# Router logits by token: x as the stationary operand, eight moving columns

## The chip, the cores and the metric

The kernel runs on all 8 cores of one Trainium2 chip (trn2). Each core computes 16 of the 128 sequences, with no exchange between cores. The time is that of the slowest core, in microseconds of the device.

## What is computed

Four residual layers over x (128 sequences of 64 tokens, 256 features): an attention (L0) with a key and value from null_kv, a cosine attention (L1) with a bias from a small network over positions, a mixture of experts (L2), and an attention (L3) like L0. The change lies in the router of L2:

```python
logits_h = x @ wt.T                      # tokens x 8 experts
logits_g = jnp.repeat(g @ wg.T, s, axis=0)
scores = jax.nn.softmax((logits_h + logits_g) / 2)
topk_w, topk_idx = jax.lax.top_k(scores, 2)     # weights normalised to sum 1
gp = _leaky(jnp.einsum('th,ehm->etm', x, w_gate))
up = jnp.einsum('th,ehm->etm', x, w_up)
y_all = jnp.einsum('etm,emh->eth', gp * up, w_down)
y = sum of the two chosen y_all, weighted, + the shared expert
```

## The kernel before

A core's 1,024 tokens are two groups of 512; a group is four tiles of 128 tokens. Attention works in units (layer, group) and in a unit tile by tile. TensorE, ScalarE (ACT), VectorE (DVE) and GpSimd (POOL) each have their own program, in an order written by hand, and meet in semaphores.

Precise products with fp32r operands are made in three passes: each operand is split into a high and a low part, and high x high, high x low and low x high are summed in one PSUM bank (`passes`). For every group of the experts a "front" (`front(g, i)`, on PE and on ACT) makes ready what the experts need:

- i = 0 and 1: x of the group is transposed into `proj_ps` (L894) (for group 0, step 1 into `pair_ps`), ACT copies it to the high part of `xT` (L1271), DVE subtracts to get the low part (`front_low`, L1947).
- i = 2: the logits. `wtT`, the router's weights, is the stationary operand, padded with zeros from 8 to 128 columns, and xT with 512 tokens the moving one. Two K-chunks times three passes are six products (L901). The result has experts as rows and tokens as columns, and ACT copies it to `logitsT` (L1273).
- i = 3: four transposes (L904) bring the logits into token order; DVE adds the logits of the condition (`route_logits`, L1954).
- i = 4: the routing weights, three bf16 parts, are transposed (L908) once DVE has done the softmax, the ranks and the split of the weights (`rank_experts`, `route`, up to L1987), and ACT copies them (L1275).

For group 0 the front lies in the last tile of L1 and in the head of `experts()`: on PE the logits, half of an output projection of an attention tile (L812), the transposes of the logits, the transposes of the last probabilities (L776, which wait for POOL's L1451), the rest of the projection, then the first expert products (L938). On DVE `route_logits(0)` follows the last sums of the softmax (L1870, L1873). For group 1 the front is spread over the chunks of group 0's experts: step i = 1, 2, 3 stands behind the down products (L968) of chunk 4, 5, 6 (`FRONT_AT`), and DVE's `route_logits(1)` lies at chunk 6. A chunk is one of the eight experts or one of two halves of the shared one.

In the setup PE warms up (L621), transposes the condition's and router's weights (L633 to L636), transposes normalised x of group 0 (L701), makes the condition's logits (L642), warms up again and starts the kv and q products of L0 (L724). L642 waits for `router_ready`, which DVE gives at the end of `router_operands`: two small copies, four multiplications by zero that clear `wtT` (L1587), and the two real parts of it (L1590, L1591). Behind these lie DVE's low parts of the kv and q weights (L1641) and of xT (L1780).

`front_free` and `front_done` count the front's steps, `FRONT` of them to a group.

Of the kernel before, what the change touches and what calls it, by code (L numbers as in the profile page):

```python
# [9 lines left out]
P = 128  # L10
D = 256
KC = D // P
# [13 lines left out]
E = 8  # L26
# [13 lines left out]
F32 = mybir.dt.float32  # L40
# [4 lines left out]
ALU = mybir.AluOpType  # L45
# [108 lines left out]
    return SPLITS.index((what, pair)) + 1  # L154


FRONT = 5
FRONT_AT = [3, 4, 5, 6]
ROUTE_AT = 7
AFTER_AT = [6, 7]  # L160

# [34 lines left out]
def program(nc, a, out):  # L196
    ctx = ExitStack()
    with ctx:
# [84 lines left out]
            return {"x": rstd[:, TPG:2 * TPG], "rest": rstd[:, 1:TPG], "pos": rstd[:, 0:1], "null": krn[:, 0:1], "k": krn[:, :]}[kind]  # L283


        wtT = split("wtT", [P, KC, P])
        lower = sb("lower", [P, E, E])
        cond_logits = sb("cond_logits", [P, NT, E])
        selE = sb("selE", [P, E, P], BF16)
# [35 lines left out]
        expert_weights = ((gate_parts, w_gate), (s_gate_parts, s_gate), (s_up_parts, s_up), (s_down_parts, s_down))  # L325
        act = [qT[:, 1, n, :] for n in range(2)]
        hid = [qT[:, 1, 2 + n, :] for n in range(2)]
        logitsT = sq[:, 0, :]


        tmp = late_w["wo"].rearrange("p c n -> p (c n)")
# [284 lines left out]
        def _(pe):  # L616
# [260 lines left out]
            def front(g, i):  # L877

                par, x, bank = g % 2, group(g) if g < NG else xn, front_bank(g, i)

                pe.wait_ge(proj_free[0], (STEPS_BEFORE[MOE_AFTER] + 1) // 2)
                pe.wait_ge(proj_free[1], STEPS_BEFORE[MOE_AFTER] // 2)
                if i == 2:
                    pe.wait_ge(xT_high, KC * (MOE_AFTER + g + 1))
                    pe.wait_ge(front_free, g * FRONT + (KC if g else 1))
                elif g or i > KC:
                    pe.wait_ge(front_free, g * FRONT + i)
                if i < KC:
                    if g < NG:
                        pe.wait_ge(x_done, MOE_AFTER - NG + g + 1)  # L890
                    else:
                        pe.wait_ge(xn_ready, MOE_AFTER + 1)
                    for t in range(TPG):
                        last = nc.tensor.transpose(bank[:, t * P:(t + 1) * P], x[:, t, i * P:(i + 1) * P], ident[:, :])  # L894
                elif i == 2:
                    products = passes(wtT, xT_parts[par])
                    steps = [(w[:, k, :], b[:, k, :]) for n in (0, 2, 1) for w, b in products[n:n + 1] for k in range(KC)]
                    for n, (lhsT, rhs) in enumerate(steps):
                        if n == 2 * KC:
                            pe.wait_ge(front_free, g * FRONT + KC)  # L900
                        last = nc.tensor.matmul(proj_ps[:, :], lhsT, rhs, start=(n == 0), stop=(n == len(steps) - 1))  # L901
                elif i == 3:
                    for t in range(TPG):
                        last = nc.tensor.transpose(proj_ps[:, t * P:(t + 1) * P], logitsT[:, t * P:(t + 1) * P], ident[:, :])  # L904
                else:
                    pe.wait_ge(w3_ready, g + 1)
                    for t in range(TPG):
                        last = nc.tensor.transpose(proj_ps[:, :].bitcast(BF16)[0:3 * E, t * P:(t + 1) * P],  # L908
                                                   w3[:, t, :], identb[:, :])
                last.then_inc(front_done, 1)  # L910
# [61 lines left out]
            def experts():  # L972

                end = MOE_TILES
                front(0, 2)
                out_projection(end - 2, 0)
                front(0, 3)
                probs_transposed(end - 1, 0)
                out_projection(end - 2, 1)
                probs_transposed(end - 1, 1)  # L980
                gate_up(0, 0, [0])
                values(end - 1)
                gate_up(0, 0, [1])
                gate_up(0, 1, [0])
                front(0, 4)
                out_projection(end - 1, 0)
                weight_rows(0, 0)
                out_projection(end - 1, 1)
                gate_up(0, 1, [1])
                for g in range(NG):  # L990
                    for c in range(NCH):

                        chunk = g * NCH + c
                        if g and c == 0:

                            gate_up(g, c, [0])
                            front(g, FRONT - 1)
                            gate_up(g, c, [1])
                        elif chunk >= 2:
                            gate_up(g, c)  # L1000
                        if g + 1 < NG and c == FRONT_AT[0] + 1:
                            front(g + 1, 0)
                        if chunk and c < E:
                            weight_rows(g, c)
                        if chunk >= 2:
                            down(*divmod(chunk - 2, NCH))
                        if c in FRONT_AT[1:] and g + 1 < NG:
                            front(g + 1, FRONT_AT.index(c))
                        if c in AFTER_AT and g == NG - 1:
                            front(NG, AFTER_AT.index(c))  # L1010
                item(MOE_AFTER, *items_of(MOE_AFTER)[0])
                for c in (NCH - 2, NCH - 1):
                    down(NG - 1, c)
# [28 lines left out]
        def _(sa):  # L1042
# [221 lines left out]
                        normalised_x(u + 1, [n - NP // 2 + 1])  # L1264

            def front(g, i):
                if i == 3:
                    return
                sa.wait_ge(front_done, g * FRONT + i + 1)
                if i < KC:  # L1270
                    nc.scalar.activation(xT_parts[g % 2][0][:, i, :], front_bank(g, i), ACT.Copy).then_inc(xT_high, 1)  # L1271
                elif i == 2:
                    nc.scalar.activation(logitsT, proj_ps[:, :], ACT.Copy).then_inc(front_free, 1)  # L1273
                else:
                    nc.scalar.activation(w3T[g % 2][0:3 * E], proj_ps[:, :].bitcast(BF16)[0:3 * E, 0:GW], ACT.Copy  # L1275
                                         ).then_inc(front_free, 1)
# [21 lines left out]

            def experts():
                end = MOE_TILES  # L1300
                front(0, 2)
                take_probs(end - 1, 0)
                router_exp(0)
                take_probs(end - 1, 1)
                take_y(end - 2)
                leaky(0, 0)
                for b in range(SEQ):
                    take_out(end - 1, b)
                leaky(0, 1)
                front(0, 4)  # L1310
                take_y(end - 1)
                for g in range(NG):
                    for c in range(NCH):
                        if g or c > 1:
                            leaky(g, c)
                        if g == 0 and 4 <= c < 7:
                            for k in range(KC):
                                split_high(c - 3, k)
                        if g + 1 < NG:
                            if c in FRONT_AT:  # L1320
                                front(g + 1, FRONT_AT.index(c))
                            if c == NCH - 1:
                                front(g + 1, FRONT - 1)
                            if c == ROUTE_AT:
                                router_exp(g + 1)
                        if g == NG - 1 and c == 4:
                            normalised_x(MOE_AFTER)
                            for k in range(KC):
                                prepare("L3", "kv", k)
                        if g == NG - 1 and c in AFTER_AT:  # L1330
                            front(NG, AFTER_AT.index(c))
                        if g == NG - 1 and c >= E:
                            prepare("L3", "q", c - E)
                        round_hidden(g, c)
# [219 lines left out]
        def _(ve):  # L1554
# [26 lines left out]
            def router_operands():  # L1581
                ve.wait_ge(setup_pe, 1)
                nc.vector.tensor_copy(condT, y_ps[0:G64, 0:B])
                nc.vector.tensor_copy(wgT, y_ps[0:G64, P:P + E])
                for part in wtT:
                    for k in range(KC):
                        last = ts(part[:, k, :], ident[:, :], 0.0, None, ALU.mult)  # L1587
                linked(last)
                src = y_ps[:, 2 * P:2 * P + KC * E].rearrange("p (k e) -> p k e", k=KC)
                linked(nc.vector.tensor_copy(wtT[0][:, :, 0:E], src))  # L1590
                tt(wtT[1][:, :, 0:E], src, wtT[0][:, :, 0:E].bitcast(F32), ALU.subtract).then_inc(router_ready, 1)  # L1591

            def take_router_logits():
                ve.wait_ge(setup_pe, 2)
# [353 lines left out]
                   ).then_inc(front_free, 1)  # L1948

            def route_logits(g):  # L1950
                ve.wait_ge(front_done, g * FRONT + 4)
                if g == 0:
                    ve.wait_ge(lgt_landed, 16 * SEQ)
                tt(lg, proj_ps[:, :].rearrange("p (t n) -> p t n", t=TPG)[:, :, 0:E], cond_logits[:, g * TPG:(g + 1) * TPG, :],  # L1954
                   ALU.add).then_inc(front_free, 1)
                ve.wait_ge(front_free, g * FRONT + 4)
                linked(nc.vector.tensor_reduce(lmax, lg, AX_X, ALU.max))
                tt(lg, lg, lmax.to_broadcast([P, TPG, E]), ALU.subtract).then_inc(lg_ready, 1)

# [158 lines left out]
```

## Time and profile before

| what | us |
|---|---|
| median of three runs | 425.18 (424.14 to 450.24) |
| the profiled execution | 425.57 |
| its span on the slowest core (4) | 423.8 |
| spans of the cores | 418.3 to 423.8 |
| PE busy, slowest core | 382.4 (90%) |
| DVE busy | 283.5 (67%) |
| ACT busy | 213.7 (50%) |
| POOL busy | 175.9 (42%) |

The profile is of one execution and of its slowest core, except where another core is named. Busy time of PE is that of matmuls, whose ends are modelled; PEld is the load of a stationary operand. The share of the chain that ended last is 60% PE, 19% DVE, 6% issue, 5% ACT and 5% POOL. A single figure for a stage tells less than its timeline: which wait ends last there.

### The profile page before, as it was taken

The page shows a single profiled execution, that of the slowest core. Times are in us where ns is not written, and L with a number is a line of the kernel's source. Part 1 is how long each engine was busy: PE and PEld are TensorE (multiplying, and loading weights), DVE is VectorE, ACT ScalarE, POOL GpSimd, SP SyncE. Part 2 cuts the span into 40 slices and gives each one's busy share as a digit, 9 for nine tenths or more (in the row PEclk, how much of TensorE's full clock was granted, in tenths as well). Part 3 has the DMA queues.
Part 4 walks back from the last instruction along what each step waited for, and adds up shares of the span by engine and source line. Part 5 has one row for each costly group of instructions (what it writes and reads, how often), then busy time and mean ns, then how long its engine had stood idle before and what let it go on. Part 6 is the DMA issues. An engine that isn't in the chain of part 4 may idle for free.

```text
span 423.8 us, 9334 instructions; the slowest of 8 cores (418.3 to 423.8 us)
## 1 busy us (share of the span) xinstructions
PE 382.4 (90%) x3662; PEld 293.7 (69%) x3670; DVE 283.5 (67%) x636; ACT 213.7 (50%) x390; POOL 175.9 (42%) x256
## 2 busy tenths in 40 slices
PE   4598999999799887998898899999999989999984
PEld 4476766766577565766666688888888767767762
DVE  2636879999726899429878776766556343568763
ACT  1467475657244545865564325322525475665651
POOL 4646455656501565304773632200000213668851
PEclk9799999999898998999999999999999999999999
DMA  6650300230000008400000019000000000000020
GB/s 158 143 163 3 124 2 3 59 107 0 2 2 2 2 2 233 140 2 3 2 2 0 2 6 248 22 2 0 2 0 2 0 2 2 2 2 2 2 76 25
DMA packets 24788, 16.40 MB, mean 39 GB/s; under 512 B 10896, under 2 KB 23976, under 8 KB 24744
## 3 DMA queue, kind: packets, MB, share of 16 engines
q1 hardware_dynamic: 24744, 15.80, 14.2%
q8 instruction: 29, 0.48, 0.5%
q14 instruction: 15, 0.12, 0.1%
HBM read 14.74 MB, written 1.06 MB: 37 GB/s over the span
## 4 chain that ended last, share of the span: by engine, by line
PE 60%; DVE 19%; issue 6%; ACT 5%; POOL 5%; DMA 2%; SPq 1%; ACTq 0%; DVEq 0%; POOLq 0%
PE y_ps L812 10%; PE proj_ps L724 8%; PE pair_ps L724 8%; PE scores_ps L938 6%; PE pv_ps L968 4%; PE prT_ps L776 3%; PE y_ps L968 3%; PE pv_ps L938 3%; DVE sc L1856 3%; PE prT_ps L938 3%; PE pv_ps L793 3%; DVE den L1870 3%; POOL pr L1451 2%; ACT oT L1149 2%; DMA wo_late<-in_L_cond_wg 2%
## 5 line engine op out<-in xcount | busy, mean ns | idle before, releaser
L1442 POOL TENSOR_TENSOR sc<-sc,mx 128x520 f32<-128x520 f32 x48 | 51.2, 1067 | 103.0 <-DVE mx L1860 102.8
L812 PE MATMUL y_ps<-wo_late,oT 128*128 128x256 f32 x240 | 61.0, 390 | 3.2 <-ACT oT L1149 2.5
L1175 ACT ACTIVATE prT<-prT_ps 128x512 f32<-128x512 f32 x48 | 28.6, 596 | 67.9 <-PE prT_ps L776 67.9
L1451 POOL TENSOR_TENSOR pr<-sc,rc 128x512 f32<-128x512 f32 x48 | 51.5, 1073 | 0.0
L812 PEld LDWEIGHTS y_ps<-wo_late,oT 128*128 128x128 f32 x240 | 43.2, 194 | 9.2 <-ACT oT L1149 3.8
L776 PE MATMUL prT_ps<-ident,pr 128*128 128x128 f32 x192 | 30.9, 285 | 11.4 <-POOL pr L1451 11.4
L1870 DVE TENSOR_REDUCE den<-sc 128x8 f32<-128x520 f32 x48 | 32.8, 683 | 10.6 <-ACT sc L1170 10.6
L776 PEld LDWEIGHTS prT_ps<-ident,pr 128*128 128x128 f32 x192 | 22.3, 144 | 21.7 <-POOL pr L1451 15.6
L1860 DVE TENSOR_REDUCE mx<-sc 128x8 f32<-128x520 f32 x48 | 33.3, 694 | 5.1 <-DVE sc L1856 0.5
L1856 DVE TENSOR_TENSOR sc<-scores_ps,bias_late 128x512 f32<-128x512 f32 x32 | 22.0, 689 | 21.2 <-PE scores_ps L764 20.6
L812 PE MATMUL y_ps<-wo_early,oT 128*128 128x256 f32 x128 | 33.5, 399 | 1.1 <-ACT oT L1149 1.0
L1170 ACT ACTIVATE sc<-sc 128x520 f32<-128x520 f32 x48 | 30.4, 633 | 5.7 <-POOL sc L1442 5.5
L1459 POOL TENSOR_TENSOR rstd<-rs_in,minus_half 128x4 f32<-128x4 f32 (+2 forms) x12 | 10.1, 840 | 55.3 <-DVE rs_in L1692 45.1
L764 PEld LDWEIGHTS scores_ps<-kT,qT 64*64 64x64 f32 x1536 | 26.8, 135 | 6.7 <-issue 5.1
L812 PEld LDWEIGHTS y_ps<-wo_early,oT 128*128 128x128 f32 x128 | 23.8, 199 | 5.8 <-ACT oT L1149 1.0
L1125 ACT ACTIVATE qT<-pair_ps 128x512 f32<-128x512 f32 x28 | 16.7, 598 | 21.3 <-PE pair_ps L724 21.2
L764 PE MATMUL scores_ps<-kT,qT 64*64 64x64 f32 x1536 | 26.7, 218 | 0.0
L793 PE MATMUL pv_ps<-prT,vv 64*64 64x512 f32 x192 | 26.1, 615 | 0.1
L1297 ACT ACTIVATE hid_high<-qT 128x512 fp32r<-128x512 f32 x20 | 12.6, 630 | 26.9 <-PE y_ps L968 18.7
L1149 ACT ACTIVATE oT<-pv_ps,vectors_late 128x512 f32<-128x512 f32 x32 | 20.3, 684 | 6.6 <-PE pv_ps L793 6.4
L2007 DVE TENSOR_TENSOR hid_low<-qT,hid_high 128x512 fp32r<-128x512 f32 x20 | 15.2, 762 | 8.8 <-ACT hid_high L1297 8.6
L724 PE MATMUL pair_ps<-xT_even_high,wq_high 128*128 128x512 f32 x56 | 19.2, 424 | 1.2 <-ACT qT L1125 1.2
(363 smaller groups left out, 903.3 us busy)
## 6 DMA issues: line engine op xcount, KB each, us to landing
wq_landing<-in_L_cond_Wq SPq DMA_DIRECT2D x3, 1024.0 KB, 8.5
X<-in_x SPq DMA_DIRECT2D x4, 256.0 KB, 6.2
wo_early<-in_L_cond_Wo SPq DMA_DIRECT2D x1, 1024.0 KB, 9.2
wo_late<-in_L_cond_Wout SPq DMA_DIRECT2D x1, 1024.0 KB, 10.0
wo_early<-in_L_cond_w_down SPq DMA_DIRECT2D x1, 1024.0 KB, 7.0
wq_landing<-in_L_cond_w_gate SPq DMA_DIRECT2D x2, 512.0 KB, 9.4
qT<-in_L_cond_w_up SPq DMA_DIRECT2D x2, 512.0 KB, 8.8
wo_late<-in_L_cond_Wo SPq DMA_DIRECT2D x1, 1024.0 KB, 6.9
```

What stands on the lines that cost most here:

```text
L724: last = nc.tensor.matmul(out_bank, lhsT, rhs, start=(i == 0), stop=(i == len(steps) - 1))
L764: last = nc.tensor.matmul(scores_ps[b * S:(b + 1) * S, s * NP + n, :], qT[rows_of, par, n, t * P + b * S:t * P + (b + 1) * S], kT[rows_of, ...
L776: last = nc.tensor.transpose(prT_ps[:, n, :], pr[:, half * NP // 2 + n].rearrange("p s j -> p (s j)"), ident[:, :])
L793: last = nc.tensor.matmul(pv_ps[r * DH:(r + 1) * DH, b], vv[s * S:(s + 1) * S, u % 2, t, b, :], prT[s * S:(s + 1) * S, :, b * S:(b + 1) * ...
L812: last = nc.tensor.matmul(y_bank(tile), oT[:, tile % 2, n, :], w["wo"][:, n, :], start=(n == 0), stop=(n == NP - 1))
L938: last = nc.tensor.matmul(bank, lhsT, rhs, start=(n == 0), stop=(n == len(steps) - 1))
L1170: nc.scalar.activation(sc_of(tile)[:, heads, :], sc_of(tile)[:, heads, :], ACT.Exp).then_inc(exp_done, 1)
L1442: nc.gpsimd.tensor_tensor(sc_of(tile)[:, heads, :], sc_of(tile)[:, heads, :], mx[:, heads].unsqueeze(2).to_broadcast([P, HALF, S + 1]), AL ...
L1451: nc.gpsimd.tensor_tensor(pr[:, :, half, :], sc_of(tile)[:, heads, 0:S], rc[:, heads].unsqueeze(2).to_broadcast([P, HALF, S]), ALU.mult).t ...
L1856: tt(sc_of(tile)[:, heads, 0:S], scores_ps[:, heads, :], bias[:, heads, :], ALU.add).then_inc(scores_used, 1)
L1860: nc.vector.tensor_reduce(mx[:, heads], sc_of(tile)[:, heads, :], AX_X, ALU.max).then_inc(max_ready, 1)
L1870: own.add(nc.vector.tensor_reduce(den[:, heads], sc_of(tile)[:, heads, :], AX_X, ALU.add))
```

## The change

The logits are made tile by tile: the high or low part of x of 128 tokens is the stationary operand, and `wtT`, now with its 8 real columns only, the moving one. A tile takes six products, a group 24. They leave the logits in `proj_ps` in the place where the transposes put them before. Step i = 3 goes, with ACT's copy, `logitsT` and DVE's four clearing multiplications; the front has four steps. The order of the passes (high x high, low weights, low x) and the wait for the low part of x ahead of the last pass stay.

```diff
-FRONT = 5
-FRONT_AT = [3, 4, 5, 6]
+FRONT = 4
+FRONT_AT = [3, 4, 5]
@@
-        wtT = split("wtT", [P, KC, P])
+        wtT = split("wtT", [P, KC, E])
@@ PE, front
                 elif i == 2:
-                    products = passes(wtT, xT_parts[par])
-                    steps = [(w[:, k, :], b[:, k, :]) for n in (0, 2, 1) for w, b in products[n:n + 1] for k in range(KC)]
-                    for n, (lhsT, rhs) in enumerate(steps):
-                        if n == 2 * KC:
-                            pe.wait_ge(front_free, g * FRONT + KC)
-                        last = nc.tensor.matmul(proj_ps[:, :], lhsT, rhs, start=(n == 0), stop=(n == len(steps) - 1))
-                elif i == 3:
                     for t in range(TPG):
-                        last = nc.tensor.transpose(proj_ps[:, t * P:(t + 1) * P], logitsT[:, t * P:(t + 1) * P], ident[:, :])
+                        tokens = [part[:, :, t * P:(t + 1) * P] for part in xT_parts[par]]
+                        products = passes(wtT, tokens)
+                        steps = [(x[:, k, :], w[:, k, :]) for n in (0, 2, 1) for w, x in products[n:n + 1] for k in range(KC)]
+                        for n, (lhsT, rhs) in enumerate(steps):
+                            if t == 0 and n == 2 * KC:
+                                pe.wait_ge(front_free, g * FRONT + KC)
+                            last = nc.tensor.matmul(proj_ps[:, t * P:t * P + E], lhsT, rhs, start=(n == 0), stop=(n == len(steps) - 1))
@@ PE, experts
-                front(0, 3)
...
-                front(0, 4)
+                front(0, FRONT - 1)
@@ ACT, front and experts
-                elif i == 2:
-                    nc.scalar.activation(logitsT, proj_ps[:, :], ACT.Copy).then_inc(front_free, 1)
...
-                front(0, 2)
@@ DVE, router_operands
-                for part in wtT:
-                    for k in range(KC):
-                        last = ts(part[:, k, :], ident[:, :], 0.0, None, ALU.mult)
-                linked(last)
...
@@ DVE, route_logits
-                ve.wait_ge(front_done, g * FRONT + 4)
+                ve.wait_ge(front_done, g * FRONT + KC + 1)
```

## Rows read from the trace of the kernel before

**Rows 1.** Spans and clock of the cores: us from first to last instruction, mean clock

```profile
core 1: 421.9 us, clock 0.982
...
core 4: 423.8 us, clock 0.980
...
core 6: 422.5 us, clock 0.980
```

**Rows 2.** The chain that ended last, group 0's front: start, us, what

```profile
222.94 1.62 PE proj_ps L901 x6
...
236.95 0.19 DVE w L1987
```

**Rows 3.** Timeline of the same stretch: start, us, engine, line, idle before

```profile
222.91 0.30 PEld L901 LDWEIGHTS proj_ps<-xT_even_high,wtT_high 128*128 128x128 f32 x2 [1.07 <-issue]
...
224.40 1.89 PE L812 MATMUL y_ps<-wo_late,oT 128*128 128x256 f32 x8
...
225.97 0.20 DVE L1873 RECIPROCAL rc<-den 128x8 f32<-128x8 f32 x1
...
226.88 0.19 DVE L1954 TENSOR_TENSOR xn<-proj_ps,cond_logits 128x32 f32<-128x32 f32 x1 [0.70 <-PE proj_ps L904]
...
227.63 0.66 PE L776 MATMUL prT_ps<-ident,pr 128*128 128x128 f32 x4 [0.85 <-POOL pr L1451]
...
237.27 0.38 PE L908 MATMUL proj_ps<-identb,w 128*24 128x128 bf16 x4 [1.04 <-DVE w L1987]
```

**Rows 4.** The chain that ended last, in group 0's experts with group 1's front

```profile
246.91 0.72 PE y_ps L968 x6
...
262.07 1.40 PE proj_ps L901 x6
...
267.93 0.44 PE proj_ps L904 x4
```

**Rows 5.** Timeline of the setup, core 4

```profile
12.69 3.64 POOL L1364 TENSOR_SCALAR_AFFINE_SELECT selE<-selE 128x1024 bf16<-128x1024 bf16 x3
...
14.00 1.23 DVE L1587 TENSOR_SCALAR wtT_high<-ident 128x128 fp32r<-128x128 f32 x2
...
14.78 0.86 PE L701 MATMUL pair_ps<-ident,xn 128*128 128x128 f32 x4
...
15.16 1.24 DVE L1587 TENSOR_SCALAR wtT_low<-ident 128x128 fp32r<-128x128 f32 x2
...
16.87 0.22 PE L642 MATMUL y_ps<-wo_late 64*16 64x8 f32 x2 [1.24 <-DVE wtT_low L1591]
```

**Rows 6.** Instructions of L901: duration ns min/median/max, first and last start us

```profile
L901 PEld LDWEIGHTS proj_ps<-xT_even_high,wtT_low x2: 187/188/188, 223.3 to 223.5; 128*128 128x128 f32 x2
```

**Rows 7.** Timeline of the loads in L1's late projections

```profile
114.55 0.55 PEld L739 LDWEIGHTS y_ps<-pair_ones,sq 128*64 128x64 f32 x16 [0.36 <-issue]
```

**Rows 8.** Instructions of L1587: duration ns min/median/max

```profile
L1587 DVE TENSOR_SCALAR wtT_low<-ident x2: 210/658/1106, 15.2 to 15.3; 128x128 fp32r<-128x128 f32 x2
```

**Rows 9.** The chain that ended last, the kv product of L0 on core 4

```profile
19.09 2.56 PE proj_ps L724 x6
```

**Rows 10.** Core 4 by stretch: us, busy PE, PEld, DVE, ACT, POOL, clock, DMA

```profile
18.40:21.80 3.40, 3.40 (x11) 2.80 (x10) 2.95 (x4) 0.11 (x1) 0.32 (x1) 0.50 0.83 155
```

**Rows 11.** Core 3 by stretch, the same columns

```profile
14.40:18.40 4.00, 3.85 (x15) 3.43 (x16) 3.97 (x9) 1.68 (x3) 1.73 (x4) 0.57 0.96 132
18.40:21.80 3.40, 3.15 (x16) 2.38 (x15) 1.72 (x6) 2.30 (x4) 0.00 (x0) 1.00 0.77 177
```

**Rows 12.** Timeline of core 6, the condition's logits

```profile
15.78 0.22 PE L642 MATMUL y_ps<-wo_late 64*16 64x8 f32 x2 [0.29 <-DVE wtT_low L1591]
```

**Rows 13.** Timeline of core 1, the same product (no idle time before it)

```profile
16.11 0.22 PE L642 MATMUL y_ps<-wo_late 64*16 64x8 f32 x2
```

**Rows 14.** Core 4 by stretch around the end of L1's late projections, columns as before

```profile
127.00:131.10 4.10, 3.46 (x119) 2.92 (x117) 0.88 (x5) 3.18 (x7) 0.00 (x0) 0.99 0.00 0
...
131.10:134.50 3.40, 3.40 (x20) 2.65 (x10) 2.99 (x11) 0.00 (x0) 0.00 (x0) 0.51 0.02 5
```

More of the change, by code:

```diff
@@ L327, in program @@
         hid = [qT[:, 1, 2 + n, :] for n in range(2)]
-        logitsT = sq[:, 0, :]
         tmp = late_w["wo"].rearrange("p c n -> p (c n)")
@@ L1266, in front @@
             def front(g, i):
-                if i == 3:
+                if i == KC:
                     return
@@ L1309, in experts @@
                 leaky(0, 1)
-                front(0, 4)
+                front(0, FRONT - 1)
                 take_y(end - 1)
@@ L1584, in router_operands @@
                 nc.vector.tensor_copy(wgT, y_ps[0:G64, P:P + E])
-                for part in wtT:
-                    for k in range(KC):
-                        last = ts(part[:, k, :], ident[:, :], 0.0, None, ALU.mult)
-                linked(last)
                 src = y_ps[:, 2 * P:2 * P + KC * E].rearrange("p (k e) -> p k e", k=KC)
-                linked(nc.vector.tensor_copy(wtT[0][:, :, 0:E], src))
-                tt(wtT[1][:, :, 0:E], src, wtT[0][:, :, 0:E].bitcast(F32), ALU.subtract).then_inc(router_ready, 1)
+                linked(nc.vector.tensor_copy(wtT[0][:, :, :], src))
+                tt(wtT[1][:, :, :], src, wtT[0][:, :, :].bitcast(F32), ALU.subtract).then_inc(router_ready, 1)
             def take_router_logits():
@@ L1955, in route_logits @@
                    ALU.add).then_inc(front_free, 1)
-                ve.wait_ge(front_free, g * FRONT + 4)
+                ve.wait_ge(front_free, g * FRONT + KC + 1)
                 linked(nc.vector.tensor_reduce(lmax, lg, AX_X, ALU.max))
```

## Prediction

> **What bounds the kernel now.** I read the spans of the cores first. The kernel lasts as long as its slowest core, here core 4 with 423.8 us; core 6 lies 1.3 us behind and core 1 1.9 us, so what helps core 4 alone is worth at most 1.3 us [rows 1]. Then I followed the chain that ended last through the places that the edit touches.
>
> The first is group 0, ahead of the experts. The chain enters the six logits products (L901) at 222.94 and later stays on DVE's routing arithmetic until L1987 ends at 237.14 [rows 2]. The reader is to see in the timeline that TensorE is not the bound here: it waits 0.85 us for POOL's probabilities ahead of 227.63, and 1.04 us for L1987 ahead of L908. DVE in turn had ended its reciprocal at 226.17 and sat idle 0.70 us for the transposes of L904 [rows 3].
>
> The second is group 1, in the middle of the experts. In this stretch the chain is TensorE, piece after piece: L901 takes 1.40 us at 262.07, L904 0.44 us at 267.93 [rows 4]. Nothing hides a microsecond more on TensorE there.
>
> The third is the setup. On core 4 DVE fills the padded router weights with zeros (L1587, four times 128x128) from 14.00 to 16.40 and only then writes the real columns, on which L642 waits; TensorE had ended its transposes (L701) at 15.64 and starts L642 at 16.87 [rows 5].
>
> **The change, group 0.** Removed are a copy of 128x512 on ACT (L1273) and four transposes. Six products with 512 moving columns become 24 with eight, each behind its own load of 128 fp32r columns. No row shows such a product, so its pace p is bounded. The nearest row is the start of L901 itself: two loads with nothing between them take 0.30 us together, and one lasts 0.188, so the second starts 0.11 us after the first [rows 3, 6]. From below: 16 loads of 64 columns in plain f32 take 0.55 us, 0.034 us each, or 0.069 for twice the columns [rows 7]. From above: no overlap, the full 0.188 us [rows 6]. Six down products with the same kind of load and 256 moving columns take 0.72 us, 0.12 each, a nearer ceiling if eight columns cost no more than 256 [rows 4]. I take p = 0.11: the load is the longer part and hides the eight columns. 24 products are then 2.64 us, with 1.65 and 4.5 us at the ends.
>
> The Trainium skill ("TensorE: Matmul & The Clock Gate", section "Back-to-back issue gap") gives about 81 ns for a sustained pair of load and product with 128 columns. By it the 24 would take an estimated 1.9 us. The two loads of L901 stand 0.11 us apart, so I stay with the row.
>
> The logits start at 222.94 and are there at about 225.6, before DVE is free at 226.17. The addition no longer waits 0.70 us; allowing for the last product's way to PSUM I count 0.6. All of DVE's work up to L1987 moves with it, the exponential on ACT in between having slack. L908 waited 1.04 us for L1987, so TensorE takes the whole 0.6, and POOL's weight splits, which wait for the same value, move too. What hides the longer products: the output projection of 1.89 us (L812) ends at 227.5, and the next instruction waited for POOL until 227.6 anyway [rows 3]. This cover is nearly used up: each 0.01 us more of p costs 0.24 us, first of the 1.04 us before L908. Group 0: -0.6 us (between -0.7 and 0 for p up to 0.135).
>
> **The change, group 1.** 2.64 instead of 1.40 + 0.44 us on an engine without gaps: +0.8 us. With p = 0.069 it is -0.2, with 0.12 +1.0, with 0.188 +2.7. ACT's copy goes and with it its wait in front of the rounding of a hidden block, for which TensorE did not wait: worth nothing. DVE's addition at chunk 6 keeps its place in DVE's order. Both groups: +0.2 us.
>
> **The change, setup.** Four DVE instructions go, 2.3 us on core 4 up to L1590. They last 0.21 us at best and 1.1 us at worst [rows 8]; the long ones lie beside POOL's selects (L1364) [rows 5]. Router weights are ready at about 14.5, so L642 follows the transposes at 15.6 instead of 16.87: -1.27 us. L642 and the warm-up took 2.2 us up to the kv product at 19.09 [rows 9]; it now starts at 17.8, the low part of x, on DVE behind the zeros, being earlier by as much.
>
> The Trainium skill ("SBUF — State Buffer", section on the shared port pair) says that DVE and GpSimd lock one port pair for a whole instruction. The 1.1 us against 0.21 us agrees. By it a later DVE operation could inherit such a block here, which I put at about 0.2 us on the path and leave out of the sum.
>
> There is a second part. On core 4 the granted clock is 0.50 (1.2 GHz) through 18.4 to 21.8; on core 3, where TensorE had been busy 3.85 of the 4.0 us before, it is 1.00 (2.4 GHz) there [rows 10, 11]. Six products with 512 columns take 2.56 us at the low level and 1.40 at the high one [rows 4, 9]. If the closed gap brings core 4 what core 3 has, kv runs 0.6 us at the low level and the rest at the high one and ends at 19.5 instead of 21.65: -2.2 us on core 4, with 1.27 as the lower bound. POOL's bias work starts from a DVE value behind kv and moves too.
>
> The other cores have less to gain: on core 6 the wait before L642 is 0.29 us [rows 12], on core 1 there is none [rows 13]. Spans by this part: core 4 421.6 to 422.5, core 6 422.2, core 1 421.9. The slowest falls from 423.8 to about 422.2, -1.6 us.
>
> **Sum.** The profiled execution took 425.57 us, 1.8 us outside its span. 425.57 - 1.6 - 0.6 + 0.8 = 424.2 us. It lies 0.4 us above the median of 425.18; from the median the same sum gives 423.8. I predict **424.0 us**, 0.3% less.
>
> **Rivals.**
> - *The setup's gain does not reach the end.* Which core is slowest depends on when its first data land and where its clock falls. If core 6 or 1 takes one low stretch more, only the experts' +0.2 remains: 425.4 us. For it: they are within 1.9 us [rows 1]. Against it: the core that sets the end was the one with the long gap. Chance 0.25.
> - *The clock falls behind the small products* (the one on the slow side). In a stretch with products of two moving columns (L739) and of 64 (L764) TensorE was busy 3.46 of 4.1 us, and the next 3.4 us were granted 0.51 [rows 14]. Against it: the 2.6 us of small products stand between dense ones. Such a stretch costs half its length, 1.7 us, in group 1 in full: 425.7 us, and 427 if group 0 is struck too. It decides as soon as it strikes once in group 1. Chance 0.12.
> - *A product costs the whole load*, 0.188 us: group 1 +2.7; group 0's logits end at 227.4, 1.2 us after DVE is free, +1.2 where the forecast had -0.6. 425.57 - 1.6 + 1.2 + 2.7 = 427.9 us. The 0.30 us for two loads speaks against it. Chance 0.06.
> - *The pace is 0.07 us and core 6 gets its clock back sooner too*: 425.57 - 1.9 - 0.7 - 0.2, about 422.8 us. Chance 0.15.
> - The forecast: 0.42, alone 423.2 to 424.9 us.
>
> **Range.** 422.0 to 426.5 leaves out the dearest rival and the upper end of the clock's. "Faster" and "slower" mean 2%, 8.5 us, about what a measurement of this kernel tells from no change; no case comes near: faster 0.01, same 0.98, slower 0.01.
>
> **What would show it.** 24 logits products in about 2.6 us in both groups; no DVE wait before the addition in group 0, and L908 0.6 us earlier, still behind a wait for DVE; in group 1 the expert product behind the logits 1.2 us later and 0.44 us won back at chunk 6; L642 directly behind L701 on every core, and the clock at 1.00 from 18.4 us on core 4. I am wrong if the 24 need over 3 us or under 2, if the clock falls in the experts, or if the slowest core ends last for a stretch that the change does not touch.

## The result, and the profile after

The changed kernel takes 430.11 us (median of 4, 428.73 to 430.61), beside 424.66 us for the kernel before: a ratio of 1.013, with a 95% interval of 1.0101 to 1.0158. That is within 2%, as forecast, but it is 6 us above the 424.0 us predicted and outside the range, which ended at 426.5. The profiled execution took 430.23 us. Ratios, here and below, are taken over executions in the chip's faster state alone and differ by up to 0.2% from the quotient of the medians printed beside them.

Spans and mean granted clocks of four cores, as in [rows 1]:

```profile
core 0: 427.1 us, clock 0.968
...
core 3: 421.4 us, clock 0.987
core 4: 422.6 us, clock 0.979
...
core 6: 428.5 us, clock 0.964
```

Core 4, the slowest before at 423.8 us, is now below 423. Core 3 has hardly moved (422.0 before). Core 6 went from 422.5 to 428.5 and core 0 from 418.3 to 427.1, so this is not one longer piece that every core shares. Of core 0's 8.8 us, 3.4 lie ahead of its first logits product (217.35 us before, 220.73 now): its clock had one low stretch up to there before and has four now. Such stretches come and go between executions, so single cores are compared below from one mark of the experts to the next.

On core 6 the chain that ended last runs through both groups' logits. Columns: start us, us, what.

```profile
222.15 3.71 PE proj_ps L902 x24
225.86 3.62 PE y_ps L811 x8
229.48 0.85 PE prT_ps L775 x4
...
262.93 2.93 PE proj_ps L902 x24
265.87 2.77 PE scores_ps L936 x6
268.63 2.56 PE prT_ps L936 x6
271.19 0.45 PE pair_ps L946
...
273.20 1.41 PE scores_ps L936 x6
```

The 24 products take 3.71 and 2.93 us, where 2.64 were forecast. What comes behind them is dense work that the change does not touch, and it takes about twice its time: six products with 512 columns last 2.77 us at 265.87 and 1.41 at 273.20; the output projection lasts 3.62 us where it lasted 1.89 before [rows 3]. The busy times of the same core by stretch say why. Columns: stretch and its length, busy us (instructions) of PE, PEld, DVE, ACT and POOL, granted clock, DMA share, GB/s.

```profile
219.00:222.40 3.40, 3.18 (x25) 2.02 (x23) 2.19 (x4) 2.91 (x6) 2.11 (x3) 1.00 0.00 0
222.40:225.80 3.40, 3.40 (x24) 3.39 (x24) 2.84 (x9) 1.86 (x4) 1.88 (x5) 0.74 0.00 0
225.80:229.00 3.20, 3.20 (x9) 2.57 (x9) 2.98 (x5) 0.00 (x0) 1.66 (x2) 0.50 0.00 0
...
261.70:265.00 3.30, 3.30 (x32) 3.30 (x30) 2.42 (x5) 0.63 (x1) 1.63 (x5) 1.00 0.88 130
265.00:268.40 3.40, 3.40 (x11) 2.85 (x11) 0.00 (x0) 0.00 (x0) 3.11 (x3) 0.50 0.65 225
268.40:271.80 3.40, 3.40 (x10) 2.37 (x9) 0.50 (x1) 1.21 (x3) 0.84 (x1) 0.50 0.00 0
271.80:275.20 3.40, 3.40 (x22) 2.99 (x21) 2.71 (x8) 1.19 (x3) 0.00 (x0) 1.00 0.01 2
```

TensorE's clock falls to 0.50 (1.2 GHz) while the last of the small products run, at 224.0 and 265.0 us, though TensorE was busy for every moment of the 3.30 us before 265.00. It stays down for 6.8 us in each of the two places on this core. Half of 13.6 us would be 6.8, but less reaches the end. Three starts on core 6 measure it: the first logits product, and the transposes of the routing weights of either group (L908 before, L906 now). Before:

```profile
221.63 0.70 PE L901 MATMUL proj_ps<-xT_even_high,wtT_high 128*128 128x512 f32 x2 [0.22 <-DVE xT_even_low L1947]
...
235.96 0.38 PE L908 MATMUL proj_ps<-identb,w 128*24 128x128 bf16 x4 [1.04 <-DVE w L1987]
...
281.33 0.39 PE L908 MATMUL proj_ps<-identb,w 128*24 128x128 bf16 x4
```

After:

```profile
222.15 0.36 PE L902 MATMUL proj_ps<-wtT_high,xT_even_high 128*128 128x8 f32 x2 [0.22 <-DVE xT_even_low L1937]
...
238.18 0.39 PE L906 MATMUL proj_ps<-identb,w 128*24 128x128 bf16 x4
...
287.46 0.39 PE L906 MATMUL proj_ps<-identb,w 128*24 128x128 bf16 x4
```

The same two distances on all cores, by how long the clock was low there:

| us | first logits product to group 0's transposes | from there to group 1's |
|---|---|---|
| before, all cores | 14.33 | 45.37 |
| after, clock high | 14.23 (cores 2, 3) | 46.18 (cores 4, 5, 7) |
| after, low for 3.4 us | 14.36 (cores 4, 5) | 47.70 (cores 2, 3) |
| after, low for 6.8 us | 16.03 (cores 0, 1, 6, 7) | 49.28 (cores 0, 1, 6) |

In group 1, where nothing hides a microsecond of TensorE, a stretch of 3.4 us costs 1.5 us and one of 6.8 us costs 3.1. In group 0, where the transposes waited 1.04 us for DVE, the short stretch costs 0.13 us and the long one 1.8. The clock's share on core 6 is thus 1.8 + 3.1 = 4.9 us.

The Trainium skill ("TensorE: Matmul & The Clock Gate", section on the HAM clock gate) says that the gate is set by how busy TensorE has been of late. Here it was busy throughout, by the profile's count, and fell all the same; the measurement decides.

Before the change no core has a low stretch between 193 and 418 us. Now all eight have: six near 223 us and five near 264 us, three of them (0, 1 and 6) in both. The next section counts them for every kernel, by the granted clock of each core in its one profiled execution.

### The profile page after: what moved, and what is told of

Its sections match the earlier page's. It is cut to its first block, busy times and chain, and to the rows that moved or that the text cites. A ratio compares the mean times of both kernels' runs of the same rounds, so it can differ in the third digit from the quotient of the medians.

```text
span 428.5 us, 9382 instructions; the slowest of 8 cores (421.4 to 428.5 us)
## 1 busy us (share of the span) xinstructions
PE 391.1 (91%) x3690; PEld 302.1 (70%) x3698; DVE 280.3 (65%) x632; ACT 212.6 (50%) x388; POOL 175.8 (41%) x256
## 4 chain that ended last, share of the span: by engine, by line
PE 64%; DVE 16%; issue 6%; ACT 5%; POOL 4%; DMA 1%; SPq 1%; ACTq 0%; DVEq 0%; POOLq 0%
PE y_ps L811 12%; PE pair_ps L723 8%; PE proj_ps L723 8%; PE scores_ps L936 7%; PE pv_ps L966 4%; PE prT_ps L936 4%; PE prT_ps L775 4%; PE y_ps L966 3%; PE pv_ps L936 3%; PE pv_ps L792 3%; DVE sc L1846 3%; DVE den L1860 3%; POOL pr L1445 2%; ACT oT L1146 2%; PE scores_ps L763 2%
## 5 line engine op out<-in xcount | busy, mean ns | idle before, releaser
L811 PE MATMUL y_ps<-wo_late,oT 128*128 128x256 f32 x240 | 63.9, 404 | 3.2 <-ACT oT L1146 2.2
L811 PEld LDWEIGHTS y_ps<-wo_late,oT 128*128 128x128 f32 x240 | 44.9, 201 | 9.7 <-ACT oT L1146 3.4
L723 PE MATMUL pair_ps<-xT_even_high,wq_low 128*128 128x512 f32 x56 | 18.1, 404 | 2.3 <-DVE wq_low L1631 2.3
```

Of the source, the lines that this page charges most:

```text
L723: last = nc.tensor.matmul(out_bank, lhsT, rhs, start=(i == 0), stop=(i == len(steps) - 1))
L811: last = nc.tensor.matmul(y_bank(tile), oT[:, tile % 2, n, :], w["wo"][:, n, :], start=(n == 0), stop=(n == NP - 1))
```

## The experiments

The theory was now that the granted clock falls because the 24 products stream few columns through TensorE, and that this alone makes the kernel slower. Its rivals were these: the number of loads of the stationary operand, the used part of the array, the removed pad and its clearing in the setup, and a lengthened path in group 0.

| kernel | stationary, moving columns | low near 223 (cores) | low near 264 (cores) | ratio [95%] |
|---|---|---|---|---|
| before | 128, 512 | 0 | 0 | 1 |
| after | 128, 8 | 6 | 5 | 1.013 [1.010, 1.016] |
| logits alone | 128, 8 | 8 | 3 | 1.012 [1.008, 1.015] |
| 32 columns | 128, 32 | 8 | 1 | 1.002 [1.001, 1.004] |
| 64 columns | 128, 64 | 4 | 0 | 0.998 [0.996, 1.001] |
| 128 columns | 128, 128 | 0 | 0 | 1.000 [0.999, 1.001] |
| spread | 128, 8 | 5 | 0 | 1.006 [1.004, 1.009] |
| narrow stationary | 8, 512 | 0 | 0 | 1.003 [1.001, 1.004] |
| zeros early | 128, 512 | 0 | 0 | 0.998 [0.997, 1.000] |

**The two halves apart.** First the setup alone: the kernel before, with its clearing put ahead of the wait for TensorE.

```diff
+                ve.wait_ge(const_ready, 1)
+                for part in wtT:
+                    for k in range(KC):
+                        last = ts(part[:, k, :], ident[:, :], 0.0, None, ALU.mult)
+                linked(last)
                 ve.wait_ge(setup_pe, 1)
```

> The kernel before, with the four clearing multiplications of the router weights moved ahead of DVE's wait for the transposed weights: the setup part of the change alone, the logits as before. Theory 1 (the small products lower TensorE's clock in the experts): no low stretch between 215 and 300 us on any core, a span of the slowest core 0.5 to 1.6 us shorter than before, 423.0 to 424.2 us in all. Theory 2 (the shorter setup moves all work against the clock's changes, and that brought the low stretches): low stretches in the experts here too, and a time of 427 us or more.

Measured: 423.57 us (n = 10) beside 424.13, ratio 0.9984 [0.9971, 0.9997]. The edit is worth about 0.7 us; it gains, but less than half of the 1.6 forecast. It is not quite the setup of the change: the clearing is moved here and gone there, and this turns out to matter ("The same stream, fewer stationary columns").

Then the logits alone: the after kernel with the padded `wtT` and the clearing back in its old place, the product still reading eight columns.

```diff
-        wtT = split("wtT", [P, KC, E])
+        wtT = split("wtT", [P, KC, P])
-                        steps = [(x[:, k, :], w[:, k, :]) ...
+                        steps = [(x[:, k, :], w[:, k, 0:E]) ...
```

> The changed kernel with the clearing multiplications put back in their old place (weights padded, only 8 columns moved): the logits part alone. Theory 1: low stretches behind the 24 products at about 223 and 264 us on most cores, 1.7 to 3.4 us lost for each, 429 to 431 us. Theory 2: no low stretch in the experts, about 425.5 us (0.8 us for the longer products).

Measured: 428.38 us (n = 4) beside 424.13, ratio 1.0117 [1.0083, 1.015], a little under the 429 to 431 us expected. Nearly all of the loss is in the logits. Core 4 around group 1's (columns as above):

```profile
259.00:262.40 3.40, 3.40 (x32) 3.40 (x32) 3.37 (x4) 0.63 (x1) 3.05 (x5) 1.00 0.85 271
262.40:265.80 3.40, 3.40 (x12) 2.92 (x12) 2.34 (x2) 0.00 (x0) 1.66 (x2) 0.51 0.06 20
265.80:269.20 3.40, 3.40 (x10) 2.31 (x10) 0.39 (x1) 1.21 (x3) 0.00 (x0) 0.50 0.00 0
```

**The same loads, more columns.** The same 24 products read the pad's zeros as well: `n` moving columns, with n = 128, 64 and 32. Loads, order and waits are those of the after kernel; `wtT` keeps its pad, cleared early as in the first experiment.

```diff
-                        steps = [(x[:, k, :], w[:, k, :]) ...
+                        steps = [(x[:, k, :], w[:, k, 0:n]) ...
-                            last = nc.tensor.matmul(proj_ps[:, t * P:t * P + E], lhsT, rhs, ...
+                            last = nc.tensor.matmul(proj_ps[:, t * P:t * P + n], lhsT, rhs, ...
```

> The changed kernel, but each of the 24 products moves 128 columns (8 real ones and 120 of zeros, cleared ahead of the wait) instead of 8. Loads and their number are the same, so is the pace of about 0.115 us a product. Theory 1a (what counts is how little TensorE's array is streamed through): no or far fewer low stretches in the experts, about 424.5 us. Theory 1b (what counts is the chain of reloads, whatever is moved): the same low stretches as in the changed kernel, about 430 us.

Measured: 424.34 us (n = 11) beside 424.13, ratio 1.0001 [0.999, 1.0011]. With sixteen times the columns the loss of 1.3% is gone. About 1 us of it is not the clock's, as the narrow kernel below shows. The products themselves cost next to nothing more, 2.63 us in the chain of core 3 where eight columns took 2.58, and core 4 keeps its clock where the kernel with eight columns lost it:

```profile
259.96 2.63 PE proj_ps L902 x24
```

```profile
255.00:258.40 3.40, 3.40 (x28) 3.05 (x27) 3.13 (x7) 1.37 (x4) 1.60 (x5) 1.00 0.98 160
258.40:261.80 3.40, 3.40 (x24) 3.04 (x24) 1.84 (x1) 0.27 (x1) 3.11 (x3) 1.00 0.59 200
```

> As the run with 128 moving columns, with 64 (8 real, 56 of zeros). The pace stays at 0.115 us. If what counts is how much is streamed through the array, this lies between: either no low stretch in the experts and 424.3 us as with 128, or some, and 425 to 428 us. If only very few columns matter, it is as 128.

Measured: 424.36 us (n = 10) beside 424.19, ratio 0.9984 [0.9956, 1.0012]. Four cores have one stretch of 3.4 us at group 0, none at group 1.

> As the runs with 64 and 128 moving columns, with 32 (8 real, 24 of zeros), same loads and pace. Theory (what lowers the clock is how few columns are streamed in a stretch of load-bound products): somewhere between 8 and 64 the low stretches in the experts must begin. With 32 either none on any core and 424.3 us, then the bound lies between 8 and 32, or some cores show them and the time is 425 to 429 us, then between 32 and 64. Rival (the zeros beyond column 8 or the setup without clearing in the path made the difference, not the number of columns): as with 64, whatever the number; this run cannot refute it alone if it is at 424.3.

Measured: 425.23 us (n = 10) beside 423.86, ratio 1.0023 [1.0007, 1.0039]: low stretches at group 0 on all eight cores, at group 1 on one. From 128 down to 8 columns the stretches grow in number and then in length. The time follows late, since a stretch of 3.4 us in group 0 costs little: with 64 columns the first logits product and the transposes are 14.37 us apart on the four cores that have one, and 14.23 on the four that have none. Only core 5 of the kernel with 32 columns has a long one there, and it takes 16.03.

**The same stream, fewer stationary columns.** Logits by expert as before, but `wtT` has only its eight real columns, so six products load 8 columns and stream 512.

```diff
-        wtT = split("wtT", [P, KC, P])
+        wtT = split("wtT", [P, KC, E])
-                        last = nc.tensor.matmul(proj_ps[:, :], lhsT, rhs, ...
+                        last = nc.tensor.matmul(proj_ps[0:E, :], lhsT, rhs, ...
```

> The kernel before with unpadded weights: 8 stationary columns, 512 moving ones, six products, the logits in 8 rows, the copy and the transposes of 8 rows only, no clearing. Theory 1a: products of 512 moving columns keep the clock at its high level though only 8 of 128 columns of the array are used; 423.0 to 424.2 us, the gain of the setup plus 0.2 to 0.4 us for shorter transposes. Rival (the used part of the array counts): low stretches behind L901 as in the changed kernel, 427 us or more.

Measured: 425.06 us (n = 10) beside 424.13, ratio 1.0025 [1.0012, 1.0038]. No core falls in the experts, with a sixteenth of the array's columns in use. Core 2's chain has the products at their old pace ([rows 4]: 1.40 and 0.44):

```profile
260.90 1.39 PE proj_ps L901 x6
...
266.75 0.34 PE proj_ps L904 x4
```

The used part of the array is thus not what the clock follows here. The total was a miss for me: this kernel has no clearing at all and should have matched the first experiment, but it is 1.5 us above it. It loses the time ahead of the experts, since its two distances there are those of the kernel before (14.34 and 45.38). Seven of its eight cores have a low stretch near 188 us, where that kernel has one near 157 us on all eight; why is open.

The traces show one cause that the changed kernel shares. In L1's attention DVE's addition to X now starts behind POOL's multiplication of the probabilities, and beside it. Core 3 of the changed kernel:

```profile
135.66 1.04 POOL L1445 TENSOR_TENSOR pr<-sc,rc 128x512 f32<-128x512 f32 x1
...
135.90 1.09 DVE L1736 SCALAR_TENSOR_TENSOR X<-y_sb,rstd,X 128x256 f32<-128x256 f32 x1 [0.35 <-issue]
```

The same two on core 3 before, where DVE is first:

```profile
138.70 0.48 DVE L1746 SCALAR_TENSOR_TENSOR X<-y_sb,rstd,X 128x256 f32<-128x256 f32 x1
...
138.83 1.25 POOL L1451 TENSOR_TENSOR pr<-sc,rc 128x512 f32<-128x512 f32 x1
```

DVE sits idle for 0.35 us and then takes 1.09 us instead of 0.48: 1.0 us lost in all. It is so on all eight cores of the three kernels in which DVE's four clearing instructions are gone (the changed one, the narrow one with 1.10 to 1.34 us, and the spread one below). It is so on no core of the kernel before, of the first two experiments or of the one with 128 columns. Why DVE idles there is open, and no run takes this meeting away alone, so what it costs at the end is argued and not shown.

**The same products, spread.** The after kernel, but group 1's 24 go in four runs of six, with dense expert products between them (the first six at their old place, the next two runs behind either half of the next chunk's gate and up products, the last behind the down products that follow). Group 0's stay together.

```diff
+                        elif chunk == 6:
+                            gate_up(g, c, [0])
+                            front(1, 2, [1])
+                            gate_up(g, c, [1])
+                            front(1, 2, [2])
...
+                        if chunk == 6:
+                            front(1, 2, [3])
```

> The changed kernel with group 1's 24 small products cut into four runs of six (0.7 us each) with dense products between them; group 0 as in the change. Theory (a long stretch of small products lowers the clock): the low stretches near 264 us go or become rare, those near 223 us stay; about 426 to 428 us, between the change and before. Rival (any such products near each other do it, or the loads): low stretches near 264 us as often as in the change, 428 to 430 us.

Measured: 427.42 us (n = 9) beside 424.19, ratio 1.0063 [1.0038, 1.0088]. The stretches near 264 are gone on every core; those near 223, where nothing was changed, stay. Core 2:

```profile
224.50:227.90 3.40, 3.40 (x14) 3.13 (x15) 2.60 (x8) 0.51 (x1) 2.90 (x6) 0.50 0.00 0
...
262.00:265.40 3.40, 3.40 (x27) 3.14 (x25) 3.13 (x5) 0.63 (x1) 2.57 (x5) 1.00 0.73 122
265.40:268.80 3.40, 3.40 (x25) 3.10 (x24) 1.88 (x3) 1.21 (x3) 2.92 (x3) 1.00 0.67 227
```

The number of loads is the same as in the after kernel, so their number does not bring the clock down; that they stand close together does not either, as they do so with 128 columns. What is left is the unbroken run of them with little streamed between.

**Group 0's 0.6 us.** With 128 columns the clock holds and group 0 should still have won its 0.6 us. Yet L906 (L908 before) starts 14.24 us behind the first logits product, where it was 14.33: 0.1 us won. In the after kernel's timeline of core 3, which kept its clock there (start, us, engine, what, and in brackets the wait and who ended it):

```profile
221.55 0.18 DVE L1944 TENSOR_TENSOR xn<-proj_ps,cond_logits 128x32 f32<-128x32 f32 x1
...
222.10 3.73 DVE L1656 TENSOR_TENSOR wq_low<-wq_landing,wq_high 128x1024 fp32r<-128x1024 f32 x2
...
223.05 1.71 POOL L1461 TENSOR_TENSOR X<-X,y_sb 128x256 f32<-128x256 f32 x1
...
232.63 0.38 PE L906 MATMUL proj_ps<-identb,w 128*24 128x128 bf16 x4 [1.04 <-DVE w L1977]
```

The same two operations in the kernel before, on core 4:

```profile
227.53 0.73 POOL L1467 TENSOR_TENSOR X<-X,y_sb 128x256 f32<-128x256 f32 x1
...
227.55 2.93 DVE L1666 TENSOR_TENSOR wq_low<-wq_landing,wq_high 128x1024 fp32r<-128x1024 f32 x2
```

DVE's split of weights takes 3.73 us instead of 2.93, POOL's addition 1.71 instead of 0.73. From the addition to the transposes of the weights it is 11.08 us now and was 10.39 [rows 3]. The eight cores with 128 columns show the same: 3.7 and 1.7 us, and 11.1. The next kernel (128 columns) puts DVE's statistics of y, which wait for POOL's addition, ahead of that split, so that the two no longer meet.

```diff
-                split_low(0)
                 y_stats(last, 1, 1, True)
+                split_low(0)
```

> The run with 128 moving columns, with one DVE step moved: in front of the split of the gate weights (two operations of 128x1024) stand the statistics of the attention tile that came behind it. Theory (group 0's gain was lost since the split now starts 0.6 us earlier, beside POOL's addition to X, and the two block each other: 3.7 instead of 2.9 us): the split takes 2.9 us again, POOL's addition 0.7 instead of 1.7, and the transposes of the routing weights come 0.6 us earlier against the addition of the logits; 423.7 us, 0.6 less than with 128 columns. Rival (something else on the way to them is late): the split is short but they are not earlier, 424.3 us.

Measured: 423.72 us (n = 10) beside 424.19, ratio 0.9979 [0.9959, 0.9999]. Core 4:

```profile
223.73 0.18 DVE L1949 TENSOR_TENSOR xn<-proj_ps,cond_logits 128x32 f32<-128x32 f32 x1
...
225.17 0.73 POOL L1461 TENSOR_TENSOR X<-X,y_sb 128x256 f32<-128x256 f32 x1
...
226.25 2.35 DVE L1661 TENSOR_TENSOR wq_low<-wq_landing,wq_high 128x1024 fp32r<-128x1024 f32 x2
...
234.33 0.38 PE L906 MATMUL proj_ps<-identb,w 128*24 128x128 bf16 x4
```

Both operations are short again, and L906 waits for nobody. From the addition it is 10.60 us on this core and on core 0, and 10.34 to 10.35 on the other six. From the first logits product it is 13.76 and 13.50, 0.6 to 0.8 us less than before: the gain forecast for group 0 is there once the new meeting of DVE and POOL is removed.

**Together.** Zeros early, group 0 by token with 128 columns and the new order, group 1 as in the kernel before.

```diff
+                    for t in range(TPG) if g == 0 else ():
+                        ... six products with 128 moving columns
...
+                    if g == 0:
+                        last.then_inc(front_done, 2)
+                        return
```

> A candidate: clearing ahead of the wait; group 0's logits by token with 128 moving columns, the copy and transposes gone there; group 1's as before with six products of 512 columns, copy and transposes; DVE's order as in the run before this one. It should have the setup's gain of 0.7 us, group 0's 0.6 us and none of group 1's 0.8 us: 423.0 us. If the clock or a conflict of DVE and POOL takes group 0's part again: 423.6 us, as with the clearing moved alone.

Measured: 422.66 us (n = 10) beside 424.19, ratio 0.996 [0.994, 0.9981]. It is below both kernels, 0.4% under before, and no core's clock falls in the experts. The two distances are 13.76 and 45.36 us.

## Why the prediction was wrong

The step that failed is the rival "the clock falls behind the small products", which the sum left out. I priced it at one stretch of 3.4 us, 1.7 us lost, 425.7 or 427 us, and gave it a chance of 0.12, because "the 2.6 us of small products stand between dense ones". Two terms of the sum failed beside it, the setup's -1.6 and group 0's -0.6. The runs showed in place of the first:

- *It happens almost always, not seldom.* In the profiled execution all eight cores fell, at group 0, group 1 or both. The dense products around them did not save the clock; four runs of six did, in the spread kernel.
- *It lasts twice as long as I took.* Four of the eight cores had stretches of 6.8 us, and three of them had two. The term was sized from [rows 14], where the stretch lasted 3.4 us. A single one of 3.4 us in group 1 cost 1.5 us, near the 1.7 taken; in group 0 it cost 0.13 us and not the further 1.3 of "427". The long ones cost 3.1 and 1.8.
- *The slowest core collects it.* Core 6 was 1.3 us behind the slowest before. What it lost is 0.5 us ahead of the first logits product, 1.7 in group 0 and 3.9 in group 1, 6.1 us for the 6.0 by which it is longer; 4.9 of them are the clock's.

By its other steps:

- *Pace.* Right. On core 3, at the high clock, 24 products take 2.76 us in group 0 (218.37 to the output projection's start at 221.13) and 2.58 in group 1, 0.115 and 0.108 us each, where 0.11 was taken. The Trainium skill's sustained 81 ns ("TensorE: Matmul & The Clock Gate", "Back-to-back issue gap"), an estimated 1.9 us for 24, is not met. Chain of core 3:

```profile
257.37 2.58 PE proj_ps L902 x24
259.95 2.17 PE scores_ps L936 x6
262.12 2.29 PE prT_ps L936 x6
```

  The two pieces behind it should last 1.40 us each: this core, too, lost its clock at 260.5, for 3.4 us. It is the shortest of all, with no such stretch in group 0 and only two low stretches ahead of it, where the others have three or four.
- *Group 1, +0.8 us.* Right: with 128 columns, where the clock holds, every core takes 46.2 us from group 0's transposes to group 1's, and 45.37 before.
- *Group 0, -0.6 us.* On cores 2 to 5 the addition of the logits no longer waits, as forecast; on cores 0, 1, 6 and 7, whose clock fell earlier in the products, it waits 0.55 to 0.70 us for L902. Wrong was also that nothing would take the gain back: 0.1 us remained at the high clock, the rest having gone into the longer DVE and POOL operations. The Trainium skill ("SBUF — State Buffer", "SBUF: two separate sides") says that a DVE operation with two SBUF inputs and a POOL operation that reads SBUF exclude each other on one port pair. The trace agrees: 3.73 against 2.93 and 1.71 against 0.73 us. I had weighed this rule in the setup and not in group 0, where the moved operation was.
- *Setup, -1.6 us.* The first part holds: L642 (L641 now) follows the transposes without a wait on all eight cores. Core 4 is 2.6 us ahead by 55 us (forecast 2.2), but that number is partly luck. Its transposes ended 1.16 us earlier in this execution (14.48 against 15.64), which the edit does not touch; the closed gap is 1.24. The second part, the clock, did not happen: the low stretch is as long as it was, 6.8 us, and only starts 2.9 us earlier, and the kv product, which the forecast had mostly at the high level, takes 2.48 us (2.56 before). Core 4 after, then before:

```profile
12.10:18.90 6.80, 6.36 (x24) 5.55 (x25) 4.92 (x12) 3.61 (x5) 3.81 (x7) 0.50 0.76 109
```

```profile
15.00:21.80 6.80, 5.57 (x21) 4.54 (x20) 6.25 (x15) 2.42 (x5) 3.11 (x7) 0.50 0.58 112
```

  Of the 1.6 us, 0.7 were there when the clearing was moved (first experiment), and none is seen in the changed kernel: the mean start of group 0's first logits product over the eight cores is 220.8 us and was 220.2, while the first experiment has 218.4. DVE's addition to X beside POOL, 1.0 us, is one part of that. The rival that no gain of the setup reaches the end had a chance of 0.25 and came out, though partly for another reason than it gave.

What is shown and what is argued: that in this kernel an unbroken run of products with few streamed columns brings the clock down is shown from four sides (32, 64 and 128 columns with the same loads and the same setup, the logits alone, the spread run, the narrow stationary operand). Why some stretches last twice as long, and why group 0's place is more easily struck than group 1's (32 and 64 columns), stays open. Group 0's products follow 0.2 us of idle time and smaller products, which may be the reason; no run tested it.

## What to carry to other kernels

Before dense products with 512 moving columns are exchanged for many with few, price the clock and not only the instructions: here the exchange cost 0.8 us by its instructions and up to 4.9 us on one core by the clock. If the layout is wanted, widen the moving operand with zeros, which cost 0.05 us for 24 products behind a 128-column load, or spread the products among dense ones. When an operation starts earlier, or instructions go from a program, look at which two-input DVE operation now runs beside POOL, here and in later stages, and move the one that nobody waits for. Before a core's gain is put down to an edit, see whether the work ahead of the edit ended at the same time in both executions.

## What the runs showed of the hardware

- The granted clock is not a matter of idle time alone: core 6 was busy 3.30 of 3.30 us, most of them with products of eight columns behind their loads, and was granted 0.50 for the next 6.8 us; with 128 columns in the same 2.6 us core 4 stayed at 1.00.
- What a low stretch costs depends on what TensorE waits for: one of 3.4 us cost 1.5 us in group 1 and 0.13 us in group 0.
- A product with 128 moving columns behind its own fp32r load costs the same 0.11 us as one with eight (2.63 and 2.58 us for 24).
- An elementwise operation on a small tile suffers from POOL beside it as well. The subtraction that follows the row maxima, 128x32 on DVE, takes 0.19 us on core 3 of the changed kernel (L1948). On core 4 of the kernel with the new order it takes 1.09 us next to POOL's multiplication:

```profile
224.16 1.09 DVE L1953 TENSOR_TENSOR xn<-xn 128x32 f32<-128x32 f32 x1
...
224.17 1.04 POOL L1445 TENSOR_TENSOR pr<-sc,rc 128x512 f32<-128x512 f32 x1
```
